# A six-layer network on one core: two halves of the batch, one crossing between layers beside the other's tiles

## The diff under test

The batch is cut in two halves of two blocks, and each half is ranked and padded by itself: 23 tiles per half, 46 per layer. The program of each engine has generators whose steps stand among the chunks of the tiles at work (`pace` gives the numbers of the chunks): while one half's tiles run, the other half leaves the layer before, is normalised, gated and ranked, or leaves this layer and enters the next. Attention takes such steps among its own. RWKV has one half's leaving ahead of its own work and the next layer's first half behind it. Rows now go by token: 16 indirect scatters per half put each token's rows into the padded order in DRAM (zeroed at the start), tiles are read and written there by plain transfers from SyncE's queue, and 16 indirect gathers per half bring the results back. GpSimd's indirect transfers wait for a chunk's number (`step_in`). The one-hot table is gone. The input copy of a plain tile goes from ScalarE to VectorE.

The diff, cut to its core:

```diff
-NTILE = (2 * NT * P + E * (TS - 1)) // TS
-NA = -(-NTILE // 2) * 2
-SLOTS_BASE = 2 * NT * P
-WSLOTS, XSLOTS, PIECES, LAG = 5, 6, 4, 3
-BEHIND = 3
+HALVES = 2
+HT = NT // HALVES
+HB = NBLK // HALVES
+HTILE = (2 * HT * P + E * (TS - 1)) // TS
+NTILE = HALVES * HTILE
+WSLOTS, XSLOTS, YSLOTS, AHEAD, LAG = 5, 6, 4, 4, 3
...
+        def pace(n):
+
+            if order[n][1] == "glu" and not is_moe(n + 1):
+                return Pace(2, (15, 18, 21, 33), (22, 34), (116, 120, 136),
+                            scatter_b=(44, 2), gather_a=(98, 2))
+            if order[n][1] == "glu":
+                return Pace(2, (15, 18, 21, 33), (22, 34), (112, 114, 129),
+                            entry_a=(145, 148, 151, 163), route_a=(152, 164),
+                            scatter_b=(44, 2), gather_a=(97, 2), scatter_a=(170, 2))
+            if is_moe(n - 1):
+                return Pace(0, (53, 57, 61, 74), (62, 76), (118, 124, 148), exit_b=(12, 20, 38), shared=(4, 9, 100, 106),
+                            gather_b=(1, 2), scatter_b=(46, 2), gather_a=(98, 3))
+            return Pace(10, (27, 31, 35, 50), (37, 52), (118, 124, 148), shared=(4, 9, 100, 106),
+                        scatter_b=(58, 2), gather_a=(98, 3))
+
...
+        def tile_rows_in(sp, st, j):
+            g = st.tile(j)
+            slot, h = g % XSLOTS, j // HTILE
+            if j % HTILE == 0:
+                sp.wait_ge(sem(st + f"_xs{h}"), st.at(f"_xs{h}", 16 * 2 * HT))
+            if g >= XSLOTS:
+                sp.wait_ge(sem(st + "_gT"), g - XSLOTS + 1)
+            at = j % HTILE * TS
+            sp.dma_start(xg[:, slot, :], xs_dram[h].ap()[at:at + TS, :]).then_inc(sem(f"xg_in{slot}"), 16)
+
+        def tile_rows_out(sp, st, j):
+            g = st.tile(j)
+            at = j % HTILE * TS
+            sp.wait_ge(sem(st + "_yo"), g + 1)
+            sp.dma_start(ys_dram[j // HTILE].ap()[at:at + TS, :], yo[:, g % YSLOTS, :]).then_inc(
+                sem(f"ys_out{g % YSLOTS}"), 16)
...
+                tile_rows_in(sp, st, j)
             for j in range(NTILE):
-                tile_weights(sp, n, st, m, j)
-            sp.wait_ge(sem(st + "_scattered"), st.at("_scattered", 16 * NTILE))
-            if n == 0:
-                sp.wait_ge(sem("attn_w_ready"), 2 * OCOL // 512)
-                sp.wait_ge(sem("v_zero"), 16 * 4)
-            if feeds(n):
-                sp.wait_ge(sem("rwkv_w_ready"), 11)
-            for b in range(NBLK):
-                src = y_dram.ap().rearrange("(k t p) d -> p k t d", k=2, p=P)[:, :, TPB * b:TPB * (b + 1), :]
-                for k in range(2):
-                    sp.dma_start(y_in[:, k, TPB * b:TPB * (b + 1), :], src[:, k, :, :]).then_inc(
-                        sem(st + f"_y_in{k}{b}"), 16)
-
...
+        def token_scatter(pool, n, h, u):
+
+            st = order[n][0]
+            k, t = divmod(u, HT)
+            if u == 0:
+                pool.wait_ge(sem(st + "_pos"), st.at("_pos", h + 1))
             pool.indirect_dma_start(
-                out=xg[:, slot, :], out_offset=None, in_=xn_dram.ap()[:, :],
-                in_offset=bass.IndirectOffsetOnAxis(ap=gidx[:, j:j + 1], axis=0)).then_inc(
-                sem(st + f"_xg_in{slot}"), 16)
-
-        def scatter(pool, n, st, m, j):
-            pool.wait_ge(sem(st + "_yo"), st.at("_yo", j + 1))
+                out=xs_dram[h].ap()[:, :], out_offset=bass.IndirectOffsetOnAxis(ap=pos_i[:, h, u:u + 1], axis=0),
+                in_=xm_tok[:, HT * h + t, :], in_offset=None, bounds_check=HTILE * TS - 1, oob_is_err=False).then_inc(
+                sem(st + f"_xs{h}"), 16)
+
+        def token_gather(pool, n, h, u):
+
+            st = order[n][0]
+            t, k = divmod(u, 2)
+            if u == 0:
+                last = st.tile(HTILE * (h + 1)) - 1
+                for slot in range(YSLOTS):
+                    pool.wait_ge(sem(f"ys_out{slot}"), 16 * len(range(slot, last + 1, YSLOTS)))
+                pool.wait_ge(sem(st + "_xs1"), st.at("_xs1", 16 * 2 * HT))
+                if h == 1 and is_moe(n + 1):
+                    pool.wait_ge(sem(order[n + 1][0] + "_xs0"), order[n + 1][0].at("_xs0", 16 * 2 * HT))
             pool.indirect_dma_start(
-                out=y_dram.ap()[:, :], out_offset=bass.IndirectOffsetOnAxis(ap=sidx[:, j:j + 1], axis=0),
-                in_=yo[:, j, :], in_offset=None, bounds_check=SLOTS_BASE - 1, oob_is_err=False).then_inc(
-                sem(st + "_scattered"), 16)
+                out=y_in[:, k, t, :], out_offset=None, in_=ys_dram[h].ap()[:, :],
+                in_offset=bass.IndirectOffsetOnAxis(ap=pos_i[:, h, k * HT + t:k * HT + t + 1], axis=0)).then_inc(
+                sem(st + f"_y_in{HB * h + t // TPB}"), 16)
 
...
+        def step_in(pool, n, place):
+
+            if 0 < place <= HC * NTILE:
+                pool.wait_ge(sem(order[n][0] + "_up"), HC * order[n][0].tile(0) + place)
+
+        def entry_pool(pool, n, h, beside=None, first=0, each=0):
+            for b in range(HB * h, HB * h + HB):
+                entry_power(pool, n, b)
+            for u in range(2 * HT):
+                if beside is not None:
+                    step_in(pool, beside, first + each * u)
+                token_scatter(pool, n, h, u)
+
+        def exit_pool(pool, n, h, beside, first, each):
+            for u in range(2 * HT):
+                step_in(pool, beside, first + each * u)
+                token_gather(pool, n, h, u)
...
         def moe_pool(pool, n, st, m):
-            for b in range(NBLK):
-                rstd_pool(pool, st, "_in", b, b % 2)
+            p = pace(n)
+            if n == 0:
+                entry_pool(pool, 0, 0)
+            if is_moe(n - 1):
+                exit_pool(pool, n - 1, 1, n, *p.gather_b)
+                exit_powers(pool, n - 1, 1)
+            entry_pool(pool, n, 1, n, *p.scatter_b)
             if n == 0:
                 attn_weights(pool)
-            pool.wait_ge(sem(st + "_xn_out"), st.at("_xn_out", 16 * NBLK))
-            pool.wait_ge(sem(st + "_idx"), st.at("_idx", 1))
-            for j in range(XSLOTS):
-                gather(pool, n, st, m, j)
-            for j in range(NTILE):
-                if j + XSLOTS < NTILE:
-                    gather(pool, n, st, m, j + XSLOTS)
-                if j >= BEHIND:
-                    scatter(pool, n, st, m, j - BEHIND)
-            for j in range(NTILE - BEHIND, NTILE):
-                scatter(pool, n, st, m, j)
+            exit_pool(pool, n, 0, n, *p.gather_a)
+            exit_powers(pool, n, 0)
+            if is_moe(n + 1):
+                entry_pool(pool, n + 1, 0, n, *p.scatter_a)
+            if n + 1 == len(order):
+                for u in range(2 * HT):
+                    token_gather(pool, n, 1, u)
...
+        def behind_pe(pe, n, st, m, place):
+            p = pace(n)
+            if not m.gated:
+                for b in range(HB):
+                    yield from until(place, p.shared[b])
+                    shared_pe(pe, st, b)
+            yield from entry_pe(pe, n, 1, place, p.entry_b)
+            if not m.gated:
+                for b in range(HB, NBLK):
+                    yield from until(place, p.shared[b])
+                    shared_pe(pe, st, b)
+            if is_moe(n + 1):
+                yield from entry_pe(pe, n + 1, 0, place, p.entry_a)
...
+        def crossing_dve(v, n, h, place, exits, entry):
+
+            blocks = range(HB * h, HB * h + HB)
+            if exits:
+                yield from until(place, exits[0])
+                shares_dve(v, n - 1, h)
+            for i, b in enumerate(blocks):
+                if exits:
+                    yield from until(place, exits[1 + i])
+                    yield from exit_glu(v, n - 1, b)
+                    yield
+                yield from entry_moments(v, n, b)
+                yield
+            for b in blocks:
+                yield from entry_norm(v, n, b)
+                yield
+            yield from route(v, n, h, place, entry)
...
+        def behind_dve(v, n, st, m, place):
+            p = pace(n)
+            yield from until(place, p.start)
+            yield from crossing_dve(v, n, 1, place, p.exit_b if is_moe(n - 1) else None, p.route_b)
+            if n == 0:
+                yield from constants(v)
+            if is_moe(n + 1):
+                yield from crossing_dve(v, n + 1, 0, place, p.exit_a, p.route_a)
+            else:
+                yield from leaving_dve(v, n, 0, place, p.exit_a)
+            if feeds(n):
+                for i in range(11):
+                    rwkv_weight(i)
+                    yield
...
+            def tile_in(j):
+                g = st.tile(j)
+                if m.gated:
+                    return
+                v.wait_ge(sem(st + "_gT"), g + 1)
+                if g >= 2:
+                    v.wait_ge(sem(st + "_up"), HC * (g - 1))
...
+                for u in range(HT):
+                    pool.wait_ge(sem(st + "_proj"), st.at("_proj", u + 1))
```

(231 more changed lines are left out.)

804 lines of the change are left out of this document (427 added, 377 removed).

## The computation

```python
gate_logits = x @ Wg + bg
top_vals, top_idx = jax.lax.top_k(gate_logits, TOP_K)          # TOP_K = 2 of 8
w = jax.nn.softmax(top_vals, axis=-1)
...
h = jnp.einsum('td,edh->eth', xf, W0) + b0[:, None, :]         # d = 128, h = 512
g = jax.nn.silu(jnp.einsum('td,edh->eth', xf, W1) + b1[:, None, :])
y = jnp.einsum('eth,ehd->etd', h * g, W2) + b2[:, None, :]
out = jnp.einsum('te,etd->td', combine.reshape(n * s, NUM_EXPERTS), y)
```

## Baseline

| what | value |
|---|---|
| time, median of 3 runs | 1111.32 us (1109.87 to 1114.22) |
| time of the profiled execution | 1114.21 us |
| its span in the trace | 1112.5 us |
| busy: TensorE, its weight loads | 798.1 us (72%), 683.9 us (61%) |
| busy: VectorE, ScalarE, GpSimd | 539.6, 446.3, 432.3 us |
| mean granted TensorE clock | 0.857 |
| moved by DMA | 153.77 MB, 138 GB/s in the mean |
| chain that ended last | TensorE 58%, VectorE 23%, issue 7%, DMA 4%, ScalarE 3%, GpSimd 3% |

### One profiled run, no edit

The page is one execution under the profiler, slowest core; times in us unless marked ns, Lnnn a source line. Parts: engine busy times, 40 slices in busy tenths (PEclk is TensorE's granted clock), DMA queues, the critical chain, the costliest instruction groups (busy, mean ns, idle before and its releaser), DMA issues.

```text
span 1112.5 us, 17253 instructions
## 1 busy us (share of the span) xinstructions
PE 798.1 (72%) x5220; PEld 683.9 (61%) x5220; DVE 539.6 (49%) x1633; ACT 446.3 (40%) x1259; POOL 432.3 (39%) x448
## 2 busy tenths in 40 slices
PE   1479997478989865899973777774187868777750
PEld 1479996367777645799973566674034555667650
DVE  4734444777656537344446521113889543410117
ACT  0045554145445320455540135553086331255540
POOL 2256663022222210566631066663453210466631
PEclk9999999589989985799995579997598885699985
DMA  3279995362513003598954248775000001477752
GB/s 112 64 243 297 297 277 174 91 143 63 124 44 80 2 7 118 180 295 282 275 169 139 85 114 221 212 207 147 1 0 1 1 19 27 141 222 211 214 164 65
DMA packets 79062, 153.77 MB, mean 138 GB/s; under 512 B 11062, under 2 KB 54015, under 8 KB 78972
## 3 DMA queue, kind: packets, MB, share of 16 engines
q1 hardware_dynamic: 68988, 134.03, 40.3%
q0 software_dynamic: 9984, 18.65, 6.2%
HBM read 134.21 MB, written 20.25 MB: 139 GB/s over the span
## 4 chain that ended last, share of the span: by engine, by line
PE 58%; DVE 23%; issue 7%; DMA 4%; ACT 3%; POOL 3%; SPq 1%; POOLq 0%; ACTq 0%; DVEq 0%
PE bank L522 13%; PE bank L513 12%; PE bank L510 7%; PE bank L946 3%; DVE stats L281 2%; PE bank L529 2%; PE bank L461 2%; PE bank L936 2%; DVE oh_b L624 2%; DVE sh_tok L676 2%; PE bank L498 2%; PE bank L1271 2%; DMA y_in<-y_rows 2%; PE bank L909 1%; PE bank L478 1%
## 5 line engine op out<-in xcount | busy, mean ns | idle before, releaser
L513 PE MATMUL bank<-xt,weights 128*128 128x128 f32 x1248 | 250.7, 284 | 33.2 <-ACT xt L412 26.2
L522 PE MATMUL bank<-hid,weights 128*128 128x128 f32 x1248 | 246.8, 281 | 2.1 <-issue 1.9
L349 POOL DMA_INDIRECT xg<-xn_rows,gidx x156 | 153.1, 982 | 235.7 <-DVE gidx L630 129.9
L513 PEld LDWEIGHTS bank<-xt,weights 128*128 128x128 f32 x1248 | 197.5, 200 | 39.7 <-ACT xt L412 31.8
L522 PEld LDWEIGHTS bank<-hid,weights 128*128 128x128 f32 x1248 | 192.6, 195 | 5.7 <-issue 2.8
L356 POOL DMA_INDIRECT y_rows<-yo,sidx x156 | 157.1, 1007 | 90.7 <-issue 55.4
L651 DVE SCALAR_TENSOR_TENSOR hid<-bank,weights,act_ring 128x128 f32<-128x128 f32 x312 | 108.8, 349 | 138.9 <-ACT act_ring L423 66.6
L423 ACT ACTIVATE act_ring<-bank,weights 128x128 f32<-128x128 f32 x312 | 115.5, 371 | 105.2 <-PE bank L513 92.1
L658 DVE COPY yo<-bank 128x128 f32<-128x128 f32 x156 | 44.7, 286 | 209.2 <-remote 120.0
L423 ACT ACTIVATE hid<-bank,weights 128x128 f32<-128x128 f32 x312 | 111.5, 372 | 79.6 <-PE bank L522 50.2
L510 PE MATMUL bank<-xt,weights 128*128 128x128 f32 x624 | 128.2, 288 | 4.7 <-ACT xt L412 2.9
(11 more groups left out here) (220 smaller groups left out, 1344.1 us busy)
## 6 DMA issues: line engine op xcount, KB each, us to landing
weights<-glu_pack SPq DMA_DIRECT2D x78, 772.5 KB
weights<-mlp_pack SPq DMA_DIRECT2D x78, 514.5 KB
v_sb<-v_rows SPq DMA_DIRECT2D x48, 180.0 KB, 6.8
y_in<-y_rows SPq DMA_DIRECT2D x32, 256.0 KB, 5.3
xn_rows<-xm_tok SPq DMA_DIRECT2D x16, 256.0 KB, 2.2
v_rows<-vd SPq DMA_DIRECT2D x16, 256.0 KB, 2.8
xg<-xn_rows,gidx POOLq DMA_INDIRECT x156
y_rows<-yo,sidx POOLq DMA_INDIRECT x156
```

The costliest lines, as they stand in the source:

```text
L349: pool.indirect_dma_start(out=xg[:, slot, :], out_offset=None, in_=xn_dram.ap()[:, :], in_offset=bass.IndirectOffsetOnAxis(ap=gidx[:, j:j ...
L513: nc.tensor.matmul(banks[k % 4][:, 0:TS], wt[:, slot, o:o + P], xt[:, j % 2, :], start=True, stop=True).then_inc(sem(st + "_up"), 1)
L522: nc.tensor.matmul(YD[j % 2], wt[:, j % WSLOTS, o:o + P], hid[:, k % 4, :], start=c == 0, stop=c == HC - 1).then_inc(sem(st + "_dn"), 1)
```

## Expected

Tiles were taken to run near a fixed pace, priced from TensorE's busy time, with stretches between them to be hidden. Sum: +55 tiles, -99 stretches, +7 attention, -10 small things: 1065 us, range 1010 to 1118.

## Timing with the edit

The kernel now needs 5.9% more time.

The changed kernel takes 1176.88 us (median of 9 runs, 1168.77 to 1185.79) against 1110.41 us before (10 runs): a ratio of 1.059, interval 1.055 to 1.062. It is slower by 66 us.

The account below looks back on a forecast made before the run.

Parts of the forecast that it names:

- the tiles: Four expert layers: 46 tiles instead of 39 in each take tile time from 502 to about 557 us, +55.
- attention: Attention stage: gains about 7 us of side work placed among its own steps.
- the small things: Last term of the forecast's sum: -10 us for small things.
- the stretches without tiles: Into and out of attention, gated to ungated layer: four stretches, 117 us, shrink to some 18 us, -99.
- The start, both sides of RWKV and the end: There 16 indirect transfers, 20 us, stand exposed, replacing one-hot table and one half's routing, mixing or norm; little won.
- the price of the plain tiles: Ungated expert layers: TensorE alone needs 2.40 us per tile, so 2.45 is taken, 113 us per layer.
- shared and entry work: Ungated expert layers: about 11 us on top of the 113 us of tiles.
- The gated layers: Gated expert layers: 144 us at TensorE's busy time; transposes, gates and stalls bring it to about 152 and 157 us.
- the strongest way to the other side: Expert layers: VectorE's side pieces and fuller DMA queues stretch tiles to 3.6 and 3.0 us, kernel about 1120; slower 0.10.

## Looking back

### Why the prediction was wrong

The forecast was 1065 us, 1010 to 1118, and faster; measured were 1177 us and slower. Against the forecast's own terms the tiles came out 49 us dearer, attention 24 us, the switches between the halves, which it did not have, 24 us, the small things 8 us and the stretches without tiles 4 us: some 109 of the 112 us missed.

**What held.** The stretches without tiles around attention and between gated and plain experts were to shrink from 117 to some 18 us; they shrank to 22 us. The start, both sides of RWKV and the end were to gain little, because 16 indirect transfers of 0.97 us with 0.30 us between them take the place of what went; they changed by -2 us together, where 10 us had been counted.

**The main cause of the slower time is the price of the tiles, and most of that is padding.** Each half pads its eight experts by itself, so 46 tiles run where 39 did. The forecast knew the number but priced the tiles at +55 us; the tile stages grew by 103.5 us, where the stretches won 95 us. With nothing else changed, seven more tiles per layer in the kernel before cost 85.8 us (1198.9 against 1113.1 us), which alone takes back nine tenths of what was won. In the changed kernel 40 tiles instead of 46 took 55 us off the tile stages, 2.3 us a tile, of which 10 us came back as idle time at crossing and switches: 1127.6 us, still 1.2% slower than before. By that price the 28 padding tiles are some 65 us of the 103.5, an estimate; the rest is late rows and side work.

**The step that failed first: the price of the plain tiles, "TensorE alone needs 2.40 us, so I take 2.45".** The forecast gave each plain layer 124 us, 113 us for its 46 tiles and 11 us for shared and entry work, as if TensorE set the pace once the two indirect transfers of each tile were gone. Without the idle switches they took 142.3 us each. Part of this is TensorE's own work: it was busy 127.0 and 125.3 us in these stages, more than the 124 us for everything. The larger part is a new wait. SyncE issues the load of a tile's rows right behind that tile's weights, in a list in which both wait for the row store of the tile five places earlier; in the midst of the plain tiles such a load took 3.8 to 5.7 us to land, against 1.7 to 1.8 us at a layer's start. On the Trainium skill's page "DMA: Bandwidth & Descriptors", section "Queues, rings and completion order", it stands that each DMA engine consumes the descriptors of a queue in ring order; the trace fits this with 4.8 us behind weights and 1.7 us without, though no run puts the load on another queue. Loading the rows six tiles ahead took 22 us off (1155.1 us), 20 of them in the plain layers, and left 2 of 41 short waits of TensorE. So 20 of the 37 us by which the plain layers were dearer are shown to be late rows; the other 16 us were not taken apart. The gated layers came out 12 us dearer than foreseen together and gained 1 us by the earlier rows. The forecast had named tiles of 3.6 and 3.0 us as the strongest way to the other side, and they came at 3.5 and 3.1 us; but by its own sum this gives 1115 us (607 instead of 557), not the 1120 it wrote, and not 1177. The rest lies outside the tiles.

**The step that was missing: the way of a half through a crossing is longer than the other half's tiles.** The forecast had no idle time between halves. Inside the first plain layer 20.0 us and inside the second 3.8 us stood open: in the first, the second half's 16 gathers, mixing, norm, gates, ranks and 16 scatters took from 643.7 to 731.6 us, while the first half's tiles were through at 713.4 us. From the second gated layer the first half's way took from 549.9 to 639.9 us, while the other half's tiles were through at 626 us, and 15.8 us stayed open. With half of the indirect transfers left out the 20.0 us became 10.5 and the 3.8 us went, and the kernel took 1091.1 us, 86 us less than the change and 2.1% less than before. The 15.8 us became only 13.2, for there the first row load stood in SyncE's list behind the weights of RWKV and of five tiles. Not all of the 86 us is a loss against the kernel before: some 38 lie at the start, around RWKV and at the end, where that kernel stood about as long with other work. The places among the chunks that were chosen for the side steps are part of a half's way too; no run moves them alone.

**The term that was mis-sized: attention, +7 us foreseen, +31 us measured.** GpSimd's list is in order, and attention's own normalisation of probabilities stands in it between transfers: the wait of TensorE for it grew from 14.0 to 23.0 us. Without the 32 transfers this wait was 15.7 us, attention was 18.4 us shorter and the kernel took 1162.5 us, 14.4 us less. The other 13.5 us stayed; that VectorE's side steps and TensorE's lower granted clock (in the mean over its two levels of 1.2 and 2.4 GHz 0.93 before, 0.85 after, 0.91 without the transfers) carry them is argued, not shown.

With fewer tiles, earlier rows and half of the transfers together the kernel took 1005.1 us, 172 us less than the change, where the three one by one gave 157 us together: the costs add up. That kernel leaves out rows that the result needs, so it does not show that the expected gain can be had. Without padding and late rows, by the sum of the two runs, the change would stand at some 1106 us, an estimate: about the time before. What would be left to win lies in the switches, attention and the crossing.

### What to carry to other kernels

Cutting work in halves to hide a crossing pays only if the cut itself adds little: price the padding first, at the pace that the tiles have in the profile, and set it against the stretch that is to be hidden. Then add up the hidden way from end to end, transfers one behind the other included; if it is longer than the work it hides behind, the difference comes back as idle time at the switch. Where a transfer is taken out of a loop, look for the next wait in line, above all a small load that stands behind a large one in the same list; the same holds at a crossing, where the first load of the next layer can stand behind weights that are needed only later.

### What the runs showed of the hardware

In the changed kernel an indirect transfer of 128 rows of 512 bytes mostly held GpSimd for 0.94 to 0.98 us (a few beside attention up to 1.5 us), and where nothing else was waited for the next came 0.30 us later. Their landing did differ with what stood beside: in the changed kernel's chain two gathers during attention's loads took 8.5 and 7.9 us, and one ahead of RWKV and one at the end, with no loads beside them, 2.4 us.

```profile
241.48 8.46 DMA xm_tok<-ys_rows,pos_i
...
267.47 7.89 DMA xm_tok<-ys_rows,pos_i
...
825.21 2.43 DMA xm_tok<-ys_rows,pos_i
...
1160.13 2.40 DMA xm_tok<-ys_rows,pos_i
```
